# Megakernel of a recurrent layer and a mixture of experts: the low-rank output weights are split at the end of the first expert pair, not in its middle

## Chip, cores and metric

The kernel runs on all 8 cores of one Trainium2 chip, the same program on each. The metric is the device time in microseconds of the slowest core.

## The reference, cut to what matters

An input of 2 x 2048 x 256 goes through two residual blocks. The first is a gated linear recurrence over the sequence. The second, which the change touches, is a mixture of experts with low-rank parts. For each of F = 8 experts (width I = 176, K = 8 slots of rank R = 8):

```
def _fused_linear(x, W, qa, qb, scale, w):
    out = x @ W.T
    a = jnp.einsum('th,krh->tkr', x, qa)
    b = jnp.einsum('tkr,khr->tkh', a, qb)
    mix = jnp.einsum('tkh,tk->th', b, w)
    return out + scale[None, :] * mix

def expert(muW, gW, gqa, gqb, gs, uW, uqa, uqb, us, dW, dqa, dqb, ds, w):
    xe = x + w @ muW.T
    gate = jax.nn.silu(_fused_linear(xe, gW, gqa, gqb, gs, w))
    up = _fused_linear(xe, uW, uqa, uqb, us, w)
    return _fused_linear(gate * up, dW, dqa, dqb, ds, w)
```

The experts' outputs are summed with the router's weights, a shared expert is added, and the result is normalised and added to the input. The low-rank output weights of this case are `dqb`, scaled by `ds`: the second low-rank matrix of the down projection of all experts.

## The kernel before

Each core has 512 tokens as its own. After the recurrence, TensorE turns the normalised tokens into columns, the router's weights are found, and the experts are worked off in four pairs (p = 0 to 3). A pair's hidden width is cut into three blocks (j = 0, 1, 2 with 128, 128 and 96 rows); q = 3p + j numbers the blocks.

Precision: matrix products are made from a high and a low part of each operand (hi + lo), three matmuls for one. So every weight goes through a preparation before TensorE may use it. Weights are cut into 47 chunks of up to 128 x 512 (list `chunks`, from L253 on). A chunk n passes these stations:
- SyncE loads it into buffer n % 6 of `raw` (L374 to L380). It waits first until chunk n - 6 is done. Loads are issued strictly in the order of n.
- A "scaled" chunk is multiplied on VectorE with the "scale" chunk behind it (`chunk_scale`, L1064). The scale chunk's buffer is then free.
- ScalarE copies it into the high part (`chunk_high`, L1329).
- GpSimd subtracts: raw minus high is the low part (`chunk_low`, L1596). That frees the buffer, except for gate and up weights: there the difference goes back into the buffer, and ScalarE makes the 16-bit low part of it (`chunk_half`, L1339), and that frees the buffer.

The chunks from the middle of the work on: 22 (down projection's low-rank input weights, dqa, of pair 1), 23 and 24 (qb of pair 1 and its scale), 25 to 28 (dqb for pairs 0 and 1, its scale, dqb for pairs 2 and 3, its scale: the low-rank output weights, 128 x 512 each), 29 to 32 (gate and up weights of pair 2: two of 512 and two of 448 columns), 33 and 34 (down weights of pair 2), 35 (dqa), 36 and 37 (qb and its scale), then the same for pair 3.

Which chunks are prepared when is written out in the list `PART_ENDS` (L335): it cuts the chunks from 22 on into parts, and `part_of(p, q)` (L337) is the part in place q = 0, 1, 2 of pair p. The same places hold on three engines, each of which works strictly in the order of its own queue:
- VectorE in pair p (L1226 to L1242): the multiplies of blocks 0 and 1 with their scalar rows (`scaled`, L1079); scalings of part 0; the gate times up products (`hidden`, L1087) of blocks 0 and 1; scalings of part 1; `scaled` and `hidden` of block 2; the low-rank multiplies of pair p + 1 (L1093, L1096); the multiply behind the low-rank down product (lr_d, L1101); scalings of part 2.
- ScalarE (L1520 to L1548): for p over 0, the half copies of part 2 of pair p - 1 and the highs of part 0; the silu of blocks 0 and 1; (p = 0: highs of part 0;) the hidden high parts of blocks 0 and 1 (hid_hi); half copies of part 0, highs of part 1; silu and hid_hi of block 2; the scalar rows and low-rank high parts of pair p + 1; half copies of part 1, highs of part 2; the high part of lr_d (lr_hi).
- GpSimd (L1676 to L1689): lows of part 0; hid_lo of blocks 0 and 1; lows of part 1; hid_lo of block 2; low-rank low parts of pair p + 1; lows of part 2; the low part of lr_d (lr_lo).

TensorE in pair p (L757 to L790): scalar rows of block 0 into bank_r (`srep`, L578); gate products of blocks 0 and 1; up products; `srep(q + 1)` at L768, which waits until VectorE has multiplied block 0 with the rows in bank_r (L1079); the low-rank part of up; for p over 0 the low-rank output product of pair p - 1 (`low_rank_out`, L773, waits for lr_lo and, for the first one, at L693 for all chunks up to the dqb ones); block 2; the low-rank input of pair p + 1 (L780, waits for all of pair p + 1's chunks); the down products of pair p, which wait for the three hid_lo; the low-rank down product (L782), which VectorE's lr_d waits for.

All matmuls have the helper's line L389 in the profile, all ScalarE instructions L1256, all GpSimd ones L1556; they are told apart by their tiles.

Of the kernel before, what the change touches and what calls it, by code (L numbers as in the profile page):

```python
# [48 lines left out]
def build(nc, A):  # L49

    ctx = ExitStack()
    with ctx:
# [231 lines left out]
        ENDS = {}  # L284
# [47 lines left out]
                    range(ENDS["down0"], ENDS[0])]  # L332
        LATER = range(ENDS[0], ENDS[0] + NRAW)

        PART_ENDS = [LATER[-1] + 1, ENDS[1], ENDS["dqb"]] + [ENDS["dqb"] + 3 * (i + 1) for i in range(6)]  # L335

        def part_of(p, q):  # L337
            i = 3 * p + q
            return range(PART_ENDS[i], PART_ENDS[i + 1]) if i + 1 < len(PART_ENDS) else range(0)

# [1455 lines left out]
```

How the kernel before makes its waits and increments, by code:

```python
        def wait(eng, s, value):  # L232
            if value > 0:
                eng.wait_ge(s, value)
# [12 lines left out]
            def after(self, k):  # L248
                self.eng.wait_ge(self.sem, k)
# [72 lines left out]
        def wait_in(eng, n):  # L322
            eng.wait_ge(chunk_in[n % NRAW], 16 * (n // NRAW + 1))
# [20 lines left out]
        @block.sync  # L344
# [14 lines left out]
            def load_mask_chunk(j):
                src, n = mask_chunks[j]
                if j >= NMASK:
                    sp.wait_ge(mask_full, mask_chunks[j - NMASK][1] + 1)
                sp.dma_start(mask_raw[j % NMASK][:, 0:src.shape[-1]], src).then_inc(mask_chunk_in[j % NMASK], 16)
            for j in range(NMASK):
                load_mask_chunk(j)
            for i in range(2, SLABS):
                sp.wait_ge(xn_ready, i - 1)
                load_x(i)
            for dst, name in ((inv_i, "inv"), (expert_row, "expert_row"), (w_out, "w_out"), (router, "w_router"),
                              (b_out, "b_out"), (keep, "keep")):
                sp.dma_start(whole(dst), A[name]).then_inc(later_in, 16)
            for n, (src, cols, *_) in enumerate(chunks):
                if n == NRAW:
                    for j in range(NMASK, len(mask_chunks)):
                        load_mask_chunk(j)
                if n >= NRAW:
                    sp.wait_ge(chunk_done[n % NRAW], n // NRAW)
                sp.dma_start(raw_of(n), src).then_inc(chunk_in[n % NRAW], 16)
            for h in range(2):
                sp.wait_ge(final_ready, h + 1)
```

## Time and profile before

| what | value |
|---|---|
| median of 3 runs | 284.72 us |
| the three runs | 285.42, 284.72, 273.5 us |
| the profiled execution | 273.5 us |
| its span on the slowest core (core 2) | 271.6 us |
| TensorE matmul busy | 199.5 us (73%) |
| VectorE busy | 171.6 us (63%) |
| ScalarE busy | 125.7 us (46%) |
| GpSimd busy | 147.8 us (54%) |

The span runs from the first to the last instruction of one core; the execution's own time is taken around it. PE is TensorE, PEld its weight load, DVE VectorE, ACT ScalarE, POOL GpSimd, SP SyncE. The expert pairs take the stretch from about 165 us to 264 us of the span: pair 0 until about 191, pair 1 until about 216, pair 2 until about 241.

### The profile page before, as it was taken

How to read it: one execution, taken by the hardware profiler on the slowest of the kernel's cores; microseconds unless marked ns; L12 is line 12 of the kernel's file. 1: busy time of each engine (PE TensorE's matmuls, PEld its weight loads, DVE VectorE, ACT ScalarE, POOL GpSimd, SP SyncE). 2: the span in 40 equal slices, each digit the busy share in tenths (PEclk: the TensorE clock that was granted, in tenths of full speed). 3: DMA queues.
4: the chain of work that ended last, by engine and by line, in shares of the span. 5: the costliest groups of instructions: out<-in, count | busy, mean ns of one | idle time of the engine just before them, and what ended most of it. 6: DMA issues, size and time to landing. Idle time of an engine off the chain costs nothing. (4 is left out here: it accounts for less than half of the span.)

```text
span 271.6 us, 2961 instructions; the slowest of 8 cores (268.9 to 271.6 us)
## 1 busy us (share of the span) xinstructions
PE 199.5 (73%) x959; PEld 130.5 (48%) x959; DVE 171.6 (63%) x351; ACT 125.7 (46%) x218; POOL 147.8 (54%) x135
## 2 busy tenths in 40 slices
PE   0589911691091772079987889999999999999990
PEld 0555411450060522044444556768666856776780
DVE  0578996999999999999968751361234114313235
ACT  1227669642937892060146949254633364302200
POOL 1150062388785258959767748489645866520412
PEclk9999995599589589558999999999999999999997
DMA  5968300004042212010320500723206030000002
GB/s 124 262 213 193 120 0 0 0 4 145 0 144 78 69 31 71 0 41 0 106 68 15 187 4 3 246 84 120 92 9 198 0 94 0 0 2 0 0 2 77
DMA packets 13905, 19.03 MB, mean 70 GB/s; under 512 B 2241, under 2 KB 10050, under 8 KB 13890
## 3 DMA queue, kind: packets, MB, share of 16 engines
q1 hardware_dynamic: 13170, 18.70, 23.2%
q10 hardware_dynamic: 720, 0.13, 0.4%
q8 instruction: 8, 0.13, 0.2%
q14 instruction: 7, 0.06, 0.1%
HBM read 18.31 MB, written 0.52 MB: 69 GB/s over the span
## 5 line engine op out<-in xcount | busy, mean ns | idle before, releaser
L1556 POOL TENSOR_TENSOR hid_lo<-tmp,hid_hi 128x512 fp32r<-128x512 f32 (+1 forms) x15 | 20.5, 1375 | 28.4 <-ACT hid_hi L1256 28.4
L1079 DVE TENSOR_TENSOR tmp<-tmp,bank_r 128x512 f32<-128x512 f32 (+1 forms) x12 | 8.2, 686 | 36.4 <-ACT tmp L1256 28.7
L389 PE MATMUL bank_yy<-late 128*64 128x256 f32 (+2 forms) x96 | 13.6, 354 | 20.6 <-ACT mask_main L1256 12.4
L389 PEld LDWEIGHTS bank_yy<-late 128*64 128x64 f32 x96 | 10.4, 165 | 25.2 <-issue 24.6
L1256 ACT ACTIVATE hid_hi<-tmp 128x512 fp32r<-128x512 f32 (+1 forms) x15 | 9.3, 632 | 26.3 <-DVE tmp L1087 26.3
L1556 POOL TENSOR_TENSOR raw<-raw,gu_hi 128x512 f32<-128x512 f32 (+1 forms) x16 | 20.4, 1300 | 1.4 <-ACT gu_hi L1256 1.4
L407 PE MATMUL bank_yy<-ident,late 128*128 128x128 f32 x32 | 7.8, 424 | 13.6 <-DVE late L819 13.6
L1556 POOL TENSOR_TENSOR var_eps<-mv,powers 128x2 f32<-128x2 f32 (+1 forms) x10 | 3.3, 330 | 26.2 <-DVE mv L807 26.2
L1256 ACT ACTIVATE late<-bank_yy 16x256 f32<-16x256 f32 (+2 forms) x16 | 9.2, 574 | 17.6 <-POOL mask_rest L1556 12.4
L389 PE MATMUL bank_u<-idle_w 128*128 128x512 f16 x57 | 15.5, 419 | 1.6 <-POOL rs L1556 1.6
L1101 DVE TENSOR_TENSOR lr_d<-bank_d,wrep 128x512 f32<-128x512 f32 x4 | 2.8, 692 | 20.5 <-PE bank_d L389 20.5
L1256 ACT ACTIVATE gu_hi<-raw 128x512 fp32r<-128x512 f32 (+1 forms) x16 | 8.9, 595 | 14.3 <-DMA raw<-in_w_gu 14.3
L407 PEld LDWEIGHTS bank_yy<-ident,late 128*128 128x128 f32 x32 | 6.6, 229 | 16.0 <-DVE late L819 15.7
L389 PE MATMUL bank_yy<-down_hi,hid_hi 128*128 128x256 f32 (+1 forms) x48 | 13.6, 284 | 0.3 <-POOL hid_lo L1556 0.3
L389 PE MATMUL bank_yy<-b_out,one_row 1*128 1x256 f32 x8 | 3.7, 646 | 13.4 <-ACT mask_rest L1256 13.4
L389 PE MATMUL bank_yy<-down_lo,hid_hi 128*128 128x256 f32 (+1 forms) x48 | 13.6, 282 | 0.0
L389 PE MATMUL bank_yy<-down_hi,hid_lo 128*128 128x256 f32 (+1 forms) x48 | 13.6, 282 | 0.0
L1256 ACT ACTIVATE acts<-acts 128x512 f32<-128x512 f32 (+1 forms) x16 | 11.0, 725 | 2.6 <-DVE acts L870 2.5
L1556 POOL TENSOR_TENSOR acts<-acts,late 128x512 f32<-128x512 f32 x2 | 3.4, 1696 | 15.9 <-DVE late L871 15.9
L389 PE MATMUL bank_g<-x_hi,gu_hi 128*128 128x512 f32 (+1 forms) x24 | 12.0, 499 | 0.0
L1260 ACT ACT_TABLE_LOAD x8 | 10.3, 1283 | 3.6 <-issue 3.4
L1556 POOL TENSOR_TENSOR mask_main<-late,mask_main 16x256 fp32r<-16x256 f32 x8 | 7.3, 910 | 7.9 <-ACT mask_main L1256 7.5
(329 smaller groups left out, 719.2 us busy)
## 6 DMA issues: line engine op xcount, KB each, us to landing
late<-in_x SPq DMA_DIRECT2D x4, 512.0 KB, 7.4
late<-in_w_gu SPq DMA_DIRECT2D x8, 256.0 KB, 3.2
raw<-in_w_gu SPq DMA_DIRECT2D x8, 256.0 KB, 2.8
late<-in_w_gu SPq DMA_DIRECT2D x8, 224.0 KB, 3.6
raw<-in_w_gu SPq DMA_DIRECT2D x8, 224.0 KB, 2.8
raw<-in_w_down SPq DMA_DIRECT2D x4, 256.0 KB, 3.5
raw<-in_w_qb SPq DMA_DIRECT2D x4, 224.0 KB, 2.8
raw<-in_s_qb SPq DMA_DIRECT2D x4, 224.0 KB, 2.9
```

The source lines that it names most:

```text
L389: return nc.tensor.matmul(out, lhs, rhs, start=start, stop=stop, skip_group_check=True)
L407: return nc.tensor.transpose(out, src, ident[:, :])
L1079: tt(t[0:m, :], t[0:m, :], bank_r[0:m, :], ALU.mult).then_inc(srep_taken, 1)
L1101: tt(lr_d, bank_d[:, :], wrep[p % 2], ALU.mult).then_inc(lrd_done, 1)
L1256: return nc.scalar.activation(out, src, f, **kw)
L1260: nc.scalar.preload_act_table_set(name)
L1556: return nc.gpsimd.tensor_tensor(out, a, b_, op)
```

## The change

One entry of the list of part ends:

```
-        PART_ENDS = [LATER[-1] + 1, ENDS[1], ENDS["dqb"]] + [ENDS["dqb"] + 3 * (i + 1) for i in range(6)]
+        PART_ENDS = [LATER[-1] + 1, ENDS[1], ENDS[1]] + [ENDS["dqb"] + 3 * (i + 1) for i in range(6)]
```

In numbers, the ends were 22, 25, 29, 32, 35, ... and are 22, 25, 25, 32, 35, ... So part 1 of pair 0, which was chunks 25 to 28, is empty, and part 2 of pair 0, which was chunks 29 to 31, is chunks 25 to 31. All other parts stay. The order of the loads on SyncE stays, too, as it goes by the number of the chunk; the buffers (n % 6) stay. On VectorE the two scalings of 25 and 27 (and the freeing of 26 and 28) move from behind the `hidden` of block 1 to behind lr_d; on ScalarE the two high copies from behind the hid_hi of block 1 to behind the low-rank high parts of pair 1, ahead of the highs of 29 to 31 and of lr_hi; on GpSimd the two subtractions from between the hid_lo of blocks 1 and 2 to behind the low-rank low parts of pair 1, ahead of the lows of 29 to 31 and of lr_lo. TensorE's instructions and waits are the same.

## Rows read from the trace of the kernel before

**Rows 1.** The page: the span, and busy time of TensorE.
```profile
span 271.6 us, 2961 instructions; the slowest of 8 cores (268.9 to 271.6 us)
...
PE 199.5 (73%) x959; PEld 130.5 (48%) x959; DVE 171.6 (63%) x351; ACT 125.7 (46%) x218; POOL 147.8 (54%) x135
```

**Rows 2.** Windows, core 2: length, busy (instructions) by engine, clock, DMA.
```profile
core 2: us, PE busy (x) PEld busy (x) DVE busy (x) ACT busy (x) POOL busy (x), PEclk, DMA share, GB/s
...
184.25:184.65 0.40, 0.06 (x2) 0.08 (x1) 0.09 (x1) 0.40 (x1) 0.20 (x1) 1.00 0.87 330
184.65:198.37 13.72, 13.72 (x79) 10.07 (x79) 1.98 (x3) 6.74 (x14) 10.50 (x9) 1.00 0.24 74
198.37:231.10 32.73, 32.73 (x178) 22.88 (x176) 9.95 (x17) 14.74 (x28) 21.27 (x18) 1.00 0.21 62
```

**Rows 3.** Chain of waits in order of time: start, us, what.
```profile
177.40 3.31 POOL hid_lo L1556 x2
180.71 2.50 POOL dqb_lo L1556 x2
183.21 1.25 POOL hid_lo L1556
...
198.37 0.23 PE bank_r L389
```

**Rows 4.** All waits of TensorE, 175 to 262 us: total, times, longest.
```profile
PE bank_yy L389 <- POOL hid_lo L1556: 0.3, 1, 0.3
```

**Rows 5.** Timeline of VectorE: start, us, operation, [idle before <- releaser].
```profile
177.17 0.69 DVE L1069 TENSOR_TENSOR raw<-raw 128x512 f32<-128x512 f32 x1
...
177.97 1.59 DVE L1069 TENSOR_TENSOR raw<-raw 128x512 f32<-128x512 f32 x1
...
191.28 0.69 DVE L1101 TENSOR_TENSOR lr_d<-bank_d,wrep 128x512 f32<-128x512 f32 x1 [6.03 <-PE bank_d L389]
196.06 0.69 DVE L1079 TENSOR_TENSOR tmp<-tmp,bank_r 128x512 f32<-128x512 f32 x1 [4.08 <-ACT tmp L1256]
```

**Rows 6.** Timeline of TensorE.
```profile
190.84 0.40 PE L389 MATMUL bank_d<-hid_hi,dqa_lo 96*128 96x512 f32 x1
...
198.02 0.58 PE L389 MATMUL bank_r<-stack,select 128*128 128x512 f32 x1
```

**Rows 7.** Timeline of GpSimd.
```profile
180.66 2.55 POOL L1556 TENSOR_TENSOR dqb_lo<-raw,dqb_hi 128x512 fp32r<-128x512 f32 x2
...
187.31 3.65 POOL L1556 TENSOR_TENSOR raw<-raw,gu_hi 128x512 f32<-128x512 f32 x3
192.71 1.29 POOL L1556 TENSOR_TENSOR lr_lo<-lr_d,lr_hi 128x512 fp32r<-128x512 f32 x1 [1.76 <-ACT lr_hi L1256]
```

**Rows 8.** Timeline of ScalarE.
```profile
192.00 0.63 ACT L1256 ACTIVATE lr_hi<-lr_d 128x512 fp32r<-128x512 f32 x1 [4.58 <-DVE lr_d L1101]
192.54 1.60 ACT L1256 ACTIVATE gu_lo<-raw 128x512 f16<-128x512 f32 x3
194.05 0.56 ACT L1256 ACTIVATE gu_hi<-raw 128x448 fp32r<-128x448 f32 x1
...
195.43 0.60 ACT L1256 ACTIVATE tmp<-bank_g 128x512 f32<-128x512 f32 x1
```

**Rows 9.** Loads of weight chunks (L380), 180 to 200 us: time to landing.
```profile
DMA to landing us min/median/max: 2.3/2.6/3.7
```

**Rows 10.** Windows of cores 3 and 5 around an idle time of TensorE.
```profile
95.96:99.19 3.23, 0.00 (x1) 0.00 (x0) 2.97 (x3) 3.19 (x8) 2.55 (x3) 1.00 0.28 75
99.19:102.60 3.41, 3.19 (x16) 2.85 (x16) 3.38 (x3) 1.64 (x5) 3.33 (x3) 0.50 0.41 133
...
98.39:101.58 3.19, 0.00 (x0) 0.00 (x0) 2.93 (x3) 3.15 (x8) 2.51 (x3) 1.00 0.27 52
101.58:105.00 3.42, 3.15 (x16) 2.85 (x16) 3.39 (x3) 1.68 (x5) 3.34 (x3) 0.50 0.57 155
```

**Rows 11.** Windows of core 0 around its idle time.
```profile
98.79:100.79 2.00, 0.00 (x0) 0.03 (x1) 1.97 (x3) 1.94 (x6) 2.00 (x2) 1.00 0.61 157
100.79:102.51 1.72, 1.72 (x16) 1.48 (x16) 1.72 (x2) 1.44 (x4) 1.72 (x2) 1.00 0.82 212
```

**Rows 12.** Spans of the cores, with mean granted clock.
```profile
core 2: 271.6 us, clock 0.899
...
core 6: 271.4 us, clock 0.882
core 7: 271.5 us, clock 0.876
```

## The prediction

> **What bounds the kernel now.** I read the page's busy shares first, then the chain of waits in order of time, then TensorE's own waits, then the timeline of each engine around the edit, and last the granted clock. The page shows the slowest core at 271.6 us with TensorE busy 73% of it [rows 1]; the profiled execution took 273.5 us, so 1.9 us lie around its span. An average over stages says little here. In the stage that the edit touches (from 162 us on) TensorE is full: the windows show no idle time from 184.65 to 198.37 and none from 198.37 to 231.10, at a granted clock of 1.00 [rows 2]. So there a delay counts only if TensorE meets it, and then it counts in full: nothing later gives it back.
>
> The chain of waits is the trap. At the end of the first pair it runs over GpSimd: 3.31 us for two low parts of the hidden rows, 2.50 us for the two low parts of the low-rank output weights (dqb), 1.25 us for the third hidden part [rows 3]. This reads as if the dqb parts cost 2.5 us. But TensorE's own waits list one wait there, 0.3 us in all [rows 4], and the window from 184.25 to 184.65 shows it busy for 0.06 of 0.40, an idle time of 0.34 us [rows 2]. Until 184.25 it worked on the low-rank input of pair 1, whatever GpSimd did.
>
> **What goes.** Chunks 25 to 28 leave the middle of pair 0: on VectorE two scalings (0.69 and 1.59 us), on ScalarE two copies, on GpSimd two subtractions (2.55 us). The third hidden part on GpSimd then starts when ScalarE's copy is there, well before 183.2. The wait of 0.34 us goes; the next thing to hold TensorE is its own queue. Gain: 0.34 us, and the end of the low-rank down product moves from 190.84 + 0.40 = 191.24 to 190.90 [rows 6].
>
> At this place a rule of the Trainium skill can be weighed. The second scaling took 1.59 us against 0.69 for the first, of the same shape [rows 5]: it began at 177.97 while GpSimd worked on hidden parts, and those took 3.31 for two against 2.55 for the two dqb ones [rows 3, 7]. The Trainium skill, "SBUF — State Buffer", section "Who interferes with whom", says that a VectorE instruction with two SBUF inputs and a GpSimd one that reads SBUF exclude each other, and the later one waits for the whole of the other. By durations alone the relief on GpSimd is 2.5 us, by the rule about 3.3; the sum is the same by both, because TensorE takes only 0.34 of it. It matters for an upper bound below.
>
> **What is added at the new place.** All seven chunks 25 to 31 now form the last part of pair 0. The order in each queue is fixed: VectorE scales behind its low-rank multiply (lr_d); ScalarE makes the high copies of 25, 27, 29, 30, 31, then lr_hi, then (pair 1) the half copies of 29, 30, 31, the highs of 32, 33, 34, and only then the silu of pair 1's first gate; GpSimd makes the five low parts, then lr_lo. In the profile before, the first scaled chunk needed none of lr_d; now it stands behind it, and lr_d waits for TensorE until 191.24. All times below are on the clock of the profiled core.
> - VectorE: lr_d starts 0.04 after TensorE [rows 5, 6], so 190.94 to 191.63; the scaling of 25 follows, to 192.2.
> - ScalarE copies it (0.63 as lr_hi [rows 8], 0.03 behind) to 192.9. GpSimd starts 0.08 later, at 192.97, as lr_lo did behind lr_hi [rows 7, 8]. In the profile before it had done the three pair-2 parts by 191.0 [rows 7]; this idle time, in which it worked before, is what the move throws away.
> - GpSimd: five subtractions. Three took 3.65 (the same three) and two dqb ones 2.55 [rows 7], together some 6.15: until 199.1.
> - The load of chunk 31 goes into chunk 25's buffer, so SyncE issues it only at 194.3, when GpSimd is through with 25. It lands 2.6 later in the median of this stretch (2.3 to 3.7) [rows 9], at 196.9, its high copy is there at 197.5, and GpSimd comes to it at 198.0. Hidden by 0.5; at 3.7 it would be late by 0.6.
> - ScalarE: the half copy of 31 starts at 199.15. Before, the last of the three half copies started at 193.58 (three take 1.60 from 192.54, the last 0.56 of it), and the silu at 195.43, 1.85 later [rows 8]. The silu comes at 201.0 in place of 195.43.
> - VectorE's multiply of that gate started 0.63 after the silu did (196.06) and took 0.69 [rows 5, 8]: done at 202.3. TensorE needs it before the scalar rows of the next block may overwrite bank_r, L768.
> - TensorE: that matmul stands at 198.37 in the chain [rows 3], its start at 198.02 lies under the one before [rows 6]. With the gain it would be at 198.03; it starts at about 202.4. TensorE idles for 4.4 us, a net shift of 4.0 to 4.2. I take 4.1.
> The first output of the low-rank product (L773) waits for lr_lo: GpSimd is through with it at 199.1 + 1.3 = 200.4, before TensorE resumes. Pair 2's weights are due eight microseconds after the stall, and their copies hang on the same shifted instructions, so they keep their distance. The supply is late once.
> Bounds of this shift: 3.5 (ScalarE's and GpSimd's handoffs a little shorter), and 5.5. The upper end is a load of 3.7 us (+0.6), or the second scaling falling under the first dqb subtraction: by the row it then takes 1.59 in place of 0.69 [rows 5], which delays the second low part by up to 1.0.
>
> **The clock.** TensorE idled for about 3.4 us on four cores near 100 us, and on each of the four the granted clock fell to 0.50, that is from 2.4 to 1.2 GHz, at the end of the idle time or within 0.7 us behind it: on core 3 after 3.23 idle, on core 5 after 3.19, and it then stayed at 0.50 for 3.41 and 3.42 us while TensorE worked [rows 10]; a fifth core, idle for 2.8, fell 1.1 us behind it. Idle times of 1.8 to 2.2 us (three cores) left it at 1.00, one is shown [rows 11]. An idle time of 4.4 us on every core is nearer to the former. Most cores then spend some 3.2 us of work at half clock, and lose half of that: 1.6 us. From 0 (as core 0) to 3.4 (two such stretches in a row). The slowest core decides, and three of them lie within 0.2 of each other [rows 12], so I take 1.6.
>
> **The sum.** 4.1 + 1.6 = 5.7 us. On the profiled execution: 273.5 + 5.7 = 279.2. The three runs shown are 273.5, 284.72 and 285.42; the profiled one is the lowest, and the median lies 11 us above it. Nothing in the trace says that the change alters that distance, so I put the sum on the median: 284.72 + 5.7 = 290.4. That is 2.1% of the profiled time and 2.0% of the median.
>
> **The rivals.**
> - *Shift without a fall of the clock.* The idle time ends before the clock falls, as on core 0. For it: dense work stands on both sides. Against: four of four at 3.4 us. +4.1: 277.6, or 288.8 on the median; 1.5%, no measurable change.
> - *The queues absorb it (the other side: not slower).* ScalarE stands idle for 4.58 us before lr_hi, GpSimd for 1.76 before lr_lo [rows 7, 8], so there is room for two more copies and subtractions. If that holds, only the 0.34 is left: 273.2, or 284.4. It decides at one point: the silu must start 202.4 - 198.03 = 4.4 us earlier than I worked out, at 196.6, hence the last low part must be done by 194.7. But all five now begin at 192.97 and need 6.15. The idle time lies ahead of lr_d, and nothing that was moved can use it.
> - *The chain is right and the relief is large.* If the whole 2.5 us on GpSimd reached TensorE, and the rest were absorbed, the time were 271.0 (282.2 on the median). The 0.34 speaks against it.
> - *Late load.* Chunk 31 lands at the long end, or the scaling is blocked: 5.5 + 1.6 to 3.4, +7.1 to +8.9: 280.6 to 282.4, or 291.8 to 293.6 on the median.
>
> **How the numbers follow.** Shift with a fall of the clock: 70%, its own range +4.6 to +7.5, of which somewhat over half lies above 2%. Without a fall: 14%. Absorbed: 7%. Large relief: 2%. Late load: 7%. A measurement of this kernel can tell about 2% from no change, some 5.5 us. Above it: 0.42 from the likeliest case and 0.07 from the late load, 0.49. Faster by over 2%: 0.01, rounded up to 0.02 for what I have not seen. The rest, 0.49, is within 2%. The range reaches from the profiled run's level with the smaller sums (273.5 + 2.5 to 3 = 276) to the median's with the large ones (284.72 + 8.3 = 293): it must hold both levels, since the runs shown do.
>
> **What would show it.** In the changed profile: TensorE's wait for the third hidden part of pair 0 gone; VectorE's two 128x512 scalings right behind lr_d, both near 0.69; five GpSimd subtractions in one run from about 193; ScalarE's waits in front of the high copy and the half copy of 31; a silu at about 201; a wait of TensorE on VectorE's multiply (L1079) of 4 to 5 us ahead of bank_r; a granted clock of 0.50 for about 3.4 us around 202. Pairs 2 and 3 as before, moved. Wrong would be: no wait of TensorE at bank_r (then the absorbing rival), a wait at the low-rank output product instead, or an idle time under 3 us.

## The result, and the profile after

The changed kernel is slower: the ratio to the kernel before is 1.0256, with a 95% interval of 1.0216 to 1.0296. Over 12 runs its median is 286.91 us (279.87 to 290.13); over 14 runs taken beside them the kernel before has a median of 274.75 us (273.5 to 285.42). In many executions of either kernel (nine of these 12, six of these 14) two or more of the cores run at a lower clock, so ratios are taken among the undisturbed runs, and the rows below come from cores whose granted clock was 1.00 from the start of the experts to the place in question; core 7 is such a core in the profile of the changed kernel.

Waits of TensorE on core 7, 170 to 250 us (engine, line, for whom: total, times, longest). The wait of [rows 4] for hid_lo is gone, and this one is new:

```profile
PE bank_r L389 <- DVE tmp L1079: 4.2, 1, 4.2
```

Windows of core 7, with the columns of [rows 2]:

```profile
158.94:195.69 36.75, 36.75 (x203) 26.04 (x203) 9.38 (x17) 16.79 (x32) 20.95 (x19) 1.00 0.26 79
...
195.69:197.81 2.12, 0.00 (x1) 0.00 (x0) 0.00 (x0) 1.97 (x5) 2.12 (x2) 1.00 0.49 142
197.81:199.89 2.08, 0.00 (x0) 0.00 (x0) 0.69 (x1) 1.79 (x4) 2.08 (x3) 0.50 0.80 227
199.89:204.63 4.74, 4.74 (x18) 3.46 (x19) 2.51 (x4) 1.11 (x2) 1.47 (x3) 0.50 0.02 6
204.63:206.00 1.37, 1.37 (x10) 1.07 (x9) 0.06 (x1) 1.37 (x4) 1.37 (x2) 1.00 0.00 0
```

TensorE is full up to 195.69, idle for 4.20 us, and then works at a clock of 0.50 until 204.63. In the idle time GpSimd is busy throughout and ScalarE for 3.76 us (1.97 + 1.79). The timelines of core 7 show how it comes about (start, duration, what, idle time before it). TensorE and VectorE, which answer to [rows 5, 6]; this core runs 2.7 us ahead of the one in [rows 5, 6]:

```profile
188.16 0.40 PE L389 MATMUL bank_d<-hid_hi,dqa_lo 96*128 96x512 f32 x1
...
188.60 0.69 DVE L1101 TENSOR_TENSOR lr_d<-bank_d,wrep 128x512 f32<-128x512 f32 x1 [5.71 <-PE bank_d L389]
189.21 0.68 DVE L1069 TENSOR_TENSOR raw<-raw 128x512 f32<-128x512 f32 x1
...
190.00 0.69 DVE L1069 TENSOR_TENSOR raw<-raw 128x512 f32<-128x512 f32 x1
...
199.15 0.69 DVE L1079 TENSOR_TENSOR tmp<-tmp,bank_r 128x512 f32<-128x512 f32 x1 [8.33 <-ACT tmp L1256]
...
199.89 0.79 PE L389 MATMUL bank_r<-stack,select 128*128 128x512 f32 x1 [4.20 <-DVE tmp L1079]
```

GpSimd, which answers to [rows 7]:

```profile
175.29 2.53 POOL L1556 TENSOR_TENSOR hid_lo<-tmp,hid_hi 128x512 fp32r<-128x512 f32 x2 [1.64 <-ACT hid_hi L1256]
...
190.63 2.53 POOL L1556 TENSOR_TENSOR dqb_lo<-raw,dqb_hi 128x512 fp32r<-128x512 f32 x2 [5.40 <-ACT dqb_hi L1256]
193.13 3.60 POOL L1556 TENSOR_TENSOR raw<-raw,gu_hi 128x512 f32<-128x512 f32 x3
```

ScalarE, which answers to [rows 8]:

```profile
189.92 0.63 ACT L1256 ACTIVATE dqb_hi<-raw 128x512 fp32r<-128x512 f32 x1 [6.37 <-DVE raw L1069]
...
194.47 0.58 ACT L1256 ACTIVATE gu_hi<-raw 128x448 fp32r<-128x448 f32 x1 [2.07 <-DMA raw<-in_w_gu]
194.96 0.61 ACT L1256 ACTIVATE lr_hi<-lr_d 128x512 fp32r<-128x512 f32 x1
195.48 1.14 ACT L1256 ACTIVATE gu_lo<-raw 128x512 f16<-128x512 f32 x2
196.76 0.58 ACT L1256 ACTIVATE gu_lo<-raw 128x448 f16<-128x448 f32 x1 [0.15 <-POOL raw L1556]
...
198.54 0.57 ACT L1256 ACTIVATE tmp<-bank_g 128x512 f32<-128x512 f32 x1
```

What the reader is to see: VectorE scales right behind lr_d. GpSimd stood idle for 5.40 us before the first dqb subtraction, in time in which it worked before. From 190.63 to 196.73 it makes five low parts without a break, and 0.03 us behind the last one ScalarE makes the third half copy, for which it waited 0.15. The silu follows at 198.54, the multiply at 199.15, TensorE at 199.89. ScalarE's wait for chunk 31's load (2.07 us) lies beside GpSimd's run: its high copy was there at 195.05, GpSimd came to it at about 195.6.

One measure serves for all kernels below: the stretch from TensorE's first low-rank matmul behind the turned routing weights (161.05 on core 2 of the kernel before, behind its idle time of 0.65) to the end of the core's span. It leaves out all that precedes the experts. On cores with an undisturbed clock, in us:

| kernel | cores | stretch | TensorE's wait at bank_r | ratio (95%) |
|---|---|---|---|---|
| before | 8 | 110.6 to 111.2 | none | |
| changed | 4 | 116.3 to 117.2 | 4.2 | 1.0256 (1.0216 to 1.0296) |
| e1_fill18 | 4 | 114.5 to 114.6 | 0.3 and 18 fillers | 1.0158 (1.0072 to 1.0244) |
| e2_scale_early | 4 | 110.1 to 110.3 | none | 0.9979 (0.993 to 1.0028) |
| e3_gate_first | 8 | 113.2 to 113.6 | 1.1 to 1.3, and 1.7 at bank_d | 1.0122 (1.0047 to 1.0196) |
| e5_delay_only | 8 | 116.5 to 117.5 | 4.3 | 1.0247 (1.0198 to 1.0296) |
| e6_fill9 | 6 | 114.5 to 114.7, one 116.0 | 2.3 and 9 fillers | none |
| e7_no_dqb_low | 8 | 110.3 to 110.9, one 111.8 | none, on one core 0.4 | 0.9986 (0.996 to 1.0012) |
| e8_after_again | 8 | 117.0 to 117.6 | 4.2 to 4.4 | 1.0222 (1.0167 to 1.0277) |
| e9_half_again | 4 | 114.6 to 114.9 | 3.0 | none |
| e10_scale_again | 6 | 110.0 to 110.1 | none | 0.9991 (0.9963 to 1.0019) |

### The profile page after: what moved, and what is told of

It is laid out like the page before. It is cut to its first block, busy times and chain, and to the rows that moved or that the text cites. A ratio compares the mean times of both kernels' runs of the same rounds, so it can differ in the third digit from the quotient of the medians.

```text
span 283.6 us, 2961 instructions; the slowest of 8 cores (275.2 to 283.6 us)
## 1 busy us (share of the span) xinstructions
PE 214.0 (75%) x959; PEld 141.5 (50%) x959; DVE 170.5 (60%) x351; ACT 126.2 (44%) x218; POOL 146.4 (52%) x135
## 4 chain that ended last, share of the span: by engine, by line
PE 49%; DVE 26%; ACT 9%; DMA 5%; POOL 4%; issue 4%; SPq 0%; DVEq 0%; ACTq 0%; POOLq 0%
PE bank_yy L389 14%; PE bank_u L389 13%; PE bank_g L389 9%; PE bank_d L389 5%; DMA late<-in_x 4%; PE bank_ab L389 4%; PE bank_r L389 3%; DVE extra L914 3%; DVE late L819 3%; ACT late L1256 2%; ACT acts L1256 2%; POOL extra L1556 2%; DVE late L831 1%; DVE late L826 1%; DVE bn L803 1%
## 5 line engine op out<-in xcount | busy, mean ns | idle before, releaser
L1556 POOL TENSOR_TENSOR hid_lo<-tmp,hid_hi 128x512 fp32r<-128x512 f32 (+1 forms) x15 | 19.6, 1318 | 33.0 <-ACT hid_hi L1256 33.0
L389 PE MATMUL bank_yy<-late 128*64 128x256 f32 (+2 forms) x96 | 16.4, 400 | 19.1 <-ACT mask_main L1256 11.4
L389 PEld LDWEIGHTS bank_yy<-late 128*64 128x64 f32 x96 | 12.8, 191 | 24.4 <-issue 23.7
L389 PE MATMUL bank_u<-idle_w 128*128 128x512 f16 x57 | 18.0, 478 | 0.0
L1556 POOL TENSOR_TENSOR var_eps<-mv,powers 128x2 f32<-128x2 f32 (+1 forms) x10 | 2.4, 240 | 27.0 <-DVE mv L807 27.0
L389 PE MATMUL bank_g<-x_hi,gu_hi 128*128 128x512 f32 (+1 forms) x24 | 12.8, 535 | 0.0
L1087 DVE TENSOR_TENSOR tmp<-tmp,bank_u 128x512 f32<-128x512 f32 (+1 forms) x9 | 6.2, 685 | 9.3 <-PE bank_u L389 4.9
```

Of the source, the lines that this page charges most:

```text
L389: return nc.tensor.matmul(out, lhs, rhs, start=start, stop=stop, skip_group_check=True)
L1087: tt(tmp[TMP[j]][0:m, :], tmp[TMP[j]][0:m, :], bank[0:m, :], ALU.mult).then_inc(hid_done, 1)
L1556: return nc.gpsimd.tensor_tensor(out, a, b_, op)
```

## The experiments

My theory after the result: the scalings stand behind lr_d, so GpSimd's run of five starts when it was over before; ScalarE's half copy of chunk 31 ends with that run; the silu of pair 1 stands behind it in ScalarE's queue; TensorE waits 4.2 us; and its clock, which falls in that wait, costs 2 to 2.6 us more. The rivals: the load of chunk 31 is what is late; five chunks are too much in one part wherever they begin; the wait only moves if it is relieved; the supply of pair 2 is late by itself; the clock has no part in it.

**e1_fill18: the clock.** Behind the second up product of pair 1:

```
+                if p == 1:
+                    pe.wait_ge(lrd_done, 1)
+                    for _ in range(18):
+                        mm(bank_d[:, :], idle_w[:, 0:P], idle_w[:, :], True, True)
                 srep(q + 1)
```

> The changed kernel with 18 idle matmuls (128x512, f16, into bank_d) in TensorE's wait ahead of the second scalar rows of pair 1, so that its clock has no reason to fall; the order of all other work is that of the changed kernel. My theory (4.2 us of waiting, and 2 to 2.6 us lost to the clock behind it): the wait stays, in fillers and a rest of about 0.3 us, the granted clock stays at 1.00, and the time is 3.9 us above before, a ratio of 1.014. Rival, the clock plays no part and the whole 7 us are waiting and later supply: 1.025, as without fillers.

The rest of the wait is 0.3 us and the clock stays up. Wait and windows of core 4, same columns (VectorE's multiply is L1083 in this kernel):

```profile
PE bank_r L389 <- DVE tmp L1083: 0.3, 1, 0.3
...
199.00:203.90 4.90, 4.58 (x22) 1.81 (x21) 0.69 (x1) 4.49 (x10) 4.90 (x5) 1.00 0.74 238
203.90:210.00 6.10, 6.10 (x36) 4.41 (x36) 2.57 (x5) 2.83 (x6) 4.03 (x5) 1.00 0.11 27
```

The stretch is 114.5 us: 3.9 more than before, and 2.6 less than most cores of e8_after_again. So 3.9 us of the loss are the late silu, and the rest is the clock. The ratio, 1.0158, has too wide an interval to say so alone; the stretches of four cores agree within 0.1.

**e2_scale_early: only VectorE's place undone.**

```
-                for n in part_of(p, 1):
+                for n in part_of(p, 1) if p else range(ENDS[1], ENDS["dqb"]):
                     chunk_scale(n)
...
-                for n in part_of(p, 2):
+                for n in part_of(p, 2) if p else ():
                     chunk_scale(n)
```

> The changed kernel, but VectorE scales the two low-rank output chunks at the old place, in the middle of pair 0; ScalarE's copies and GpSimd's subtractions stay at the end. My theory (what is thrown away is the time ahead of lr_d, which only VectorE's place behind lr_d closes): GpSimd works from about 187 on through all five low parts and is done by 193.6, the silu comes at its old time, TensorE has no wait at bank_r: ratio 0.998 to 1.001. Rival, five chunks instead of three in the last part are simply too much for GpSimd and ScalarE wherever they begin: 1.010 or more. Rival, the load of chunk 31 sets it: it would be issued at about 188.6 and also be early, 1.000.

No wait at bank_r is left. The timelines of GpSimd and ScalarE on core 2 show the same five subtractions, now from 186.97 on, and the silu:

```profile
177.03 3.30 POOL L1556 TENSOR_TENSOR hid_lo<-tmp,hid_hi 128x512 fp32r<-128x512 f32 x2 [0.88 <-ACT hid_hi L1256]
...
186.97 2.54 POOL L1556 TENSOR_TENSOR dqb_lo<-raw,dqb_hi 128x512 fp32r<-128x512 f32 x2
189.48 3.63 POOL L1556 TENSOR_TENSOR raw<-raw,gu_hi 128x512 f32<-128x512 f32 x3
...
195.14 0.58 ACT L1256 ACTIVATE tmp<-bank_g 128x512 f32<-128x512 f32 x1
```

They end at 193.1, and the silu comes at 195.1. Five chunks are not too much: they were late only because VectorE's two scalings waited for TensorE's low-rank down product.

**e3_gate_first: the silu ahead of the copies.** In pair 1 the two gates stand before the half copies of 29 to 31 and the highs of 32 to 34:

```
-                if p:
+                if p > 1:
                     halves_of(part_of(p - 1, 2))
                     highs_of(part_of(p, 0))
                 gate(0)
                 gate(1)
+                if p == 1:
+                    halves_of(part_of(p - 1, 2))
+                    highs_of(part_of(p, 0))
```

> The changed kernel, but in pair 1 ScalarE makes the silu of the first two gates before the half copies of chunks 29 to 31 and the highs of 32 to 34, not after them. My theory (TensorE waits for a silu that stands behind six copies in ScalarE's queue): the wait at bank_r shrinks from 4.2 to about 1.2 us, since the silu still stands behind the high of chunk 31 and lr_hi; the clock stays up; 0.9 us above before, ratio 1.003. Rival, the low-rank output product waits for its weights or for lr_lo and the wait only moves there: 1.010 or more.

The wait at bank_r shrank as expected, but the ratio is 1.0122: there is a second wait. Waits of TensorE on core 1 (GpSimd's helper is L1559 in this kernel):

```profile
PE bank_d L389 <- POOL qb_lo L1559: 1.7, 1, 1.7
PE bank_r L389 <- DVE tmp L1079: 1.2, 1, 1.2
```

and VectorE's timeline there:

```profile
203.53 0.86 DVE L1069 TENSOR_TENSOR raw<-raw 128x448 f32<-128x448 f32 x1 [2.73 <-DMA raw<-in_s_qb]
```

The scale of pair 2's qb (chunk 37) goes into chunk 31's buffer, so its load waits for the third half copy. TensorE, which is now early, meets it at the low-rank input of pair 2. My expectation for this kernel missed that. The load was issued 9.6 us behind lr_d here, where the half copies stand behind the gates, and it landed 14.0 us behind it. In the changed kernel it was issued 8.8 us behind lr_d and had landed by 11.9 (core 7), against 2.9 and 5.5 in the kernel before (core 2), and TensorE did not wait for it. So it is later there than before; whether TensorE would meet it there without the wait at bank_r is not shown.

**e4_half_moved and e9_half_again: the load of chunk 31 or GpSimd's run.** Chunks 25 and 26 stay, 27 and 28 move; 31 is then loaded early.

```
-        PART_ENDS = [LATER[-1] + 1, ENDS[1], ENDS[1]] + ...
+        PART_ENDS = [LATER[-1] + 1, ENDS[1], ENDS[1] + 2] + ...
```

> Only chunks 27 and 28 (the second half of the low-rank output weights and its scale) move to the end of pair 0; 25 and 26 stay in the middle. Chunk 31, whose buffer is that of chunk 25, is then loaded as early as before. My theory (GpSimd's run of subtractions behind the scaling sets the silu): four subtractions instead of five, the wait shrinks by 1.25 to about 2.9 us; 2.6 us above before and 0 to 2.5 for the clock, ratio 1.010 to 1.019. Rival, the late load of chunk 31 sets it: the wait all but goes, 1.000 to 1.003.

Its ratio was 1.0181 (1.0115 to 1.0247), where the load theory wanted 1.000 to 1.003. In its profile every core worked at a granted clock of 0.81 up to the wait, which was 1.9 us, against 3.3 and 3.4 us on the two cores of the changed kernel at the same clock (4 and 5). The same kernel once more:

> Only chunks 27 and 28 moved, once more, since the first profile of it showed no undisturbed core. My theory (the run of subtractions behind the scaling): with 25 made early, GpSimd's four subtractions end 1.25 us earlier than five, and TensorE's wait at bank_r is 2.9 to 3.0 us on undisturbed cores, in place of 4.2. Rival, the load of chunk 31: the wait is under 0.5 us. The clock may fall on most cores: ratio 1.012 to 1.020.

The wait was 2.98 us on all four undisturbed cores. TensorE's wait on core 1, and ScalarE's timeline there, which shows no wait for a load, and three for GpSimd:

```profile
PE bank_r L389 <- DVE tmp L1079: 3.0, 1, 3.0
...
190.06 1.60 ACT L1256 ACTIVATE gu_hi<-raw 128x512 fp32r<-128x512 f32 x3
...
192.80 0.63 ACT L1256 ACTIVATE gu_lo<-raw 128x512 f16<-128x512 f32 x1 [0.61 <-POOL raw L1556]
194.04 0.63 ACT L1256 ACTIVATE gu_lo<-raw 128x512 f16<-128x512 f32 x1 [0.61 <-POOL raw L1556]
195.15 0.58 ACT L1256 ACTIVATE gu_lo<-raw 128x448 f16<-128x448 f32 x1 [0.48 <-POOL raw L1556]
```

One subtraction fewer, 1.2 us less waiting. The run of subtractions sets the wait; the load does not.

**e5_delay_only: the late silu without the move.** The kernel before, with nine further copies on ScalarE in pair 1:

```
+                if p == 1:
+                    act.wait_ge(lrd_high, 1)
+                    for _ in range(9):
+                        link(fn(junk[:, :], lr_hi[:, :], ACT.Copy))
                 gate(0)
```

> The kernel before, nothing moved, but nine further copies (128x512, to a tile that nobody reads) on ScalarE ahead of the silu of pair 1's first gate, which puts that silu about 5.8 us later. My theory (the change costs what the late silu costs, and the clock behind it, and nothing else): TensorE waits 4 to 4.4 us at bank_r, its clock falls and stays at 0.50 for up to 6.8 us, and the time is that of the changed kernel, a ratio of 1.024 to 1.028. Rival, a good part of the changed kernel's 7 us comes from later loads and a later supply of pair 2: then this one stays at 1.012 to 1.018.

It waits 4.3 us and costs what the change costs, 1.0247, with GpSimd idle throughout the wait and no load late. Waits and windows of TensorE on core 2 (the helpers' lines are shifted by 1 to 5):

```profile
PE bank_r L390 <- DVE tmp L1080: 4.3, 1, 4.3
PE bank_yy L390 <- POOL hid_lo L1561: 0.3, 1, 0.3
```

```profile
198.98:203.27 4.29, 0.00 (x1) 0.00 (x1) 0.69 (x1) 3.84 (x7) 0.00 (x0) 0.90 0.00 0
203.27:209.30 6.03, 6.03 (x23) 4.60 (x24) 2.57 (x5) 2.40 (x5) 1.70 (x2) 0.51 0.01 3
209.30:212.00 2.70, 2.70 (x15) 1.80 (x13) 0.00 (x0) 0.47 (x2) 2.70 (x3) 1.00 0.82 236
```

So the late silu is enough to explain the whole loss; the later supply adds nothing that can be seen in the time.

**e6_fill9: how much idle time.** As e1_fill18 with 9 fillers.

> The changed kernel with 9 idle matmuls at the start of TensorE's wait in place of 18: 1.9 us of fillers, then some 2.3 us idle. My theory (the fall comes of the idle time): with 2.3 us idle the clock stays up on most cores, as after the 1.8 to 2.2 us in the kernel before: 3.9 us above before, ratio 1.014 to 1.018. Rival, any wait of this size brings it down: 1.024.

The runs gave no ratio. In the profile, six cores are undisturbed; each idles for 2.3 us. Five keep the clock and have a stretch of 114.5 to 114.7, as with 18 fillers. On one, core 3, the clock fell 1.7 us after work had resumed, and it needed 116.0. Its windows, and those of core 0 as one of the five:

```profile
198.78:200.50 1.72, 1.72 (x10) 1.03 (x11) 0.69 (x1) 0.00 (x0) 1.09 (x2) 1.00 0.00 0
200.50:203.91 3.41, 3.41 (x16) 3.03 (x16) 1.88 (x4) 2.52 (x5) 1.97 (x2) 0.50 0.00 1
...
200.68:206.00 5.32, 5.32 (x31) 3.94 (x32) 2.57 (x5) 2.52 (x5) 3.25 (x4) 1.00 0.07 12
```

So after 2.3 us the fall came on one core of six; after 3.0 us (e9_half_again) and more it came on every undisturbed core.

**e7_no_dqb_low: was the chain of waits right?** The kernel before, its two dqb subtractions cut to two columns, and TensorE's low term read from the high parts, so that this kernel leaves out the low part of the low-rank output weights.

```
+                elif ENDS[1] <= n < ENDS["dqb"]:
+                    tt(lo[:, 0:2], raw_of(n)[:, 0:2], hi[:, 0:2].bitcast(F32), ALU.subtract).then_inc(...)
...
-                                  dqb_hi[:, p, :], dqb_lo[:, p, :], ...
+                                  dqb_hi[:, p, :], dqb_hi[:, p, :], ...
```

> The kernel before, without GpSimd's two subtractions that make the low parts of the low-rank output weights (two columns each are left, for the signal); TensorE reads the high parts in their place, so the last product's low term is not that of the reference. My theory (TensorE waits 0.34 us for what stands behind them, whatever the chain of waits says): 0.3 to 0.4 us less, ratio 0.998 to 1.000. Rival, the chain of waits is right and 2.5 us of GpSimd work go from the path: 0.991.

Without 2.5 us of work that the chain had put on the path, the time is 0.9986 (0.996 to 1.0012) of before, where 2.5 us would be 0.991. TensorE's wait of 0.34 us is gone on seven of eight cores; four of them have stretches 0.2 to 0.3 us under the shortest of before, and the middle of the eight is 0.2 us lower. On core 4 (111.8) the first scaling waited 0.6 us for the load of its scale and then took 1.37 us in place of 0.69, and TensorE waited 0.4 us at bank_r and 0.7 us for hid_lo. The chain named the right engine, but not the price.

**e8_after_again: the changed kernel on eight undisturbed cores.**

> The changed kernel once more, for a profile with as many undisturbed cores as possible beside the others of this call. Expected: a wait of 4.2 us at bank_r on each core, a granted clock of 0.50 for 6.8 us behind it, ratio 1.022 to 1.030. If the half clock lasts 3.4 us on some cores and 6.8 on others, the ratio is set by the latter.

Waits of 4.2 to 4.4 us on all eight, and a clock of 0.50 for 6.8 us in all, where [rows 10] show 3.4. Windows of core 2:

```profile
199.05:203.25 4.20, 0.00 (x1) 0.01 (x1) 0.69 (x1) 3.79 (x8) 4.20 (x4) 0.92 0.65 198
203.25:206.25 3.00, 3.00 (x10) 1.72 (x11) 0.79 (x2) 0.00 (x0) 1.06 (x2) 0.50 0.02 5
206.25:209.58 3.33, 3.33 (x16) 3.01 (x16) 1.78 (x4) 2.52 (x5) 2.00 (x2) 0.53 0.02 2
209.58:212.00 2.42, 2.42 (x12) 1.62 (x11) 0.00 (x0) 0.26 (x1) 2.42 (x3) 1.00 0.92 256
```

**e10_scale_again: the version that should lead.**

> VectorE's two scalings at the old place and the rest at the end, once more, as the version that should be ahead of both kernels: TensorE without any wait between 162 and 255 us, 0.3 to 0.4 us less than before on each undisturbed core, ratio 0.998 to 1.000, so not to be told from no change by the runs' times. If the load of chunk 31 or GpSimd's longer run matters after all, a wait at bank_r would show and the ratio would be over 1.002.

0.9991 (0.9963 to 1.0019), with e2_scale_early 0.9979: six cores at 110.0 to 110.1 us, 0.5 less than the shortest of before and a little more than the 0.3 to 0.4 expected. The cores' stretches show a gain; the runs' times can't tell it from none. Set against the same kernel before, it stands some 2.5% ahead of the changed one.

## Why the prediction was right or wrong

- *TensorE is full, so a delay counts in full.* Right. In e1_fill18, where the clock stayed up, the stretch to the end of the span is 3.9 us longer than before: the wait of 4.2 us less the 0.3 gained in pair 0.
- *The relief in pair 0 is worth 0.34 us, not 2.5.* Right. The wait is gone; by the middle core's stretch e7_no_dqb_low gained 0.2 us and the two runs of the early scaling 0.4 and 0.6.
- *VectorE and GpSimd exclude each other.* Two hidden parts took 2.53 us where no scaling fell among them (changed kernel), and 3.31 and 3.30 where one did ([rows 3], e2_scale_early). This agrees with the rule on VectorE's two SBUF inputs in the Trainium skill, "SBUF — State Buffer", section "Who interferes with whom". As the prediction had it, none of it reached TensorE.
- *The chain of the delay.* Right, step by step: lr_d, scaling at 0.6 behind it, five subtractions in 6.1 us (6.15 forecast), silu 1.8 behind the last half copy, TensorE's wait 4.20 us (4.4 forecast). The shift was 3.9 us by e1_fill18, where 4.1 was taken, from bounds of 3.5 and 5.5. The high copy of 31 was hidden by 0.5 us, as worked out. e2 shows the link from VectorE's place, e9 that from the run of subtractions, e3 that from ScalarE's copies to the silu, and e5 that from the silu to TensorE's wait and the whole loss.
- *"The supply is late once."* Right for the time of this kernel, wrong as a reason. The loads of 35 to 37 hang on the half copies of 29 to 31, not on the shifted silu. In the changed kernel the last of them was issued 8.8 us behind lr_d in place of 2.9, and TensorE did not wait for it. In e3_gate_first, where it was issued at 9.6 and TensorE came earlier, it cost 1.7 us.
- *The clock: the step that was mis-sized.* The fall was forecast, and came on every undisturbed core. But I took one stretch of 3.4 us at 0.50, from [rows 10], and it was 6.8 us on 19 of 20 cores (the four of the changed kernel's profile, e5_delay_only and e8_after_again), of which 4.6 to 6.5 us fell on working time. The term was 1.8 to 2.7 us by the stretches above (116.3 to 117.2 against 114.5), and 2.5 to 3.1 on the cores of e8_after_again, most of them near 2.6, against 1.6 forecast. My upper bound of 3.4 held it, the value taken did not. With it the sum is 3.9 + 2.6 = 6.5 us against 5.7, and the ratio of 1.0256 is some 7.0 us of 274 (5.9 to 8.1 by its interval).
- *The place of the sum: the step that failed.* I added it to the median of the three runs shown, 284.72, and forecast 290.4. That median didn't hold: over 14 runs it was 274.75. The sum belonged on the profiled execution, from whose rows it came: 279.2, where the lowest three of the changed kernel's twelve runs were 279.87, 281.14 and 282.0. The forecast of 290.4 was 3.5 us above the measured median of 286.91, and against the newly measured median of before it would mean a slowdown of 5.7%, over twice the true one. That it came so near to 286.91 is luck: the two measured medians stand 12.2 us apart, over twice my sum of 5.7, where the ratio is worth some 7.0, and I had worked out nothing that would set them further apart. The range of 276 to 293 held the median because it is 17 us wide, three times the sum. "Nothing in the trace says that the change alters that distance" was true and no reason: nothing in the trace said either that this median would hold.
- *The chances.* 0.49 for slower by over 2% and as much for within 2% was the outcome of a sum that stood at 2.1%, with the clock's term at 1.6 us; with 2.6 it would have stood at 2.5%. The two-stretch case was named, but as a bound only.

## What to carry to other kernels

Before work is moved to a later place in fixed queues, look at what the new place waits for: here two scalings of 0.69 us were set behind a product of the engine that bounds the kernel, and all that hung on them lost the idle time in which it used to run for nothing. In these runs a wait of TensorE of 3.0 us or more also brought its clock down, and so cost more than its length: after 4.2 us some 2.6 us more. Matmuls whose result nobody reads, put into the wait, took that second part away: 18 of them on all four undisturbed cores, 9 on five of six. And a price worked out from one execution belongs on that execution's time, not on a median of three.

## What was not expected of the hardware

How long the clock stayed at 0.50 went with the moment of its fall, and not with how hard TensorE worked behind it. After the wait of 3.0 us (e9_half_again, four cores) it fell 0.1 to 0.7 us after TensorE had resumed, and stayed down for 3.4 us. After 4.2 to 4.4 us of waiting (19 cores of the changed kernel, e5_delay_only and e8_after_again) it fell 0.3 to 2.3 us before work resumed, and stayed down for 6.8 us, though TensorE then worked without a break: 10 matmuls in the first 3.0 us on core 2 of e8_after_again. The twentieth core (core 6 of e5_delay_only) fell 1.0 us after resuming and was back after 3.4 us, as was core 3 of e6_fill9. For falls shortly before work resumes the rows give both: the two cores of [rows 10] fell 0.2 to 0.3 us before it and stayed down for 3.4 us, while core 6 of e9_half_again, whose clock had been at 0.81 until 184.5 us and at 1.00 since, fell 0.2 us before it and stayed down for 6.8 us. That the moment of the fall decides is read from these rows; no kernel was made that shifts it by itself. Core 1 of e9_half_again, from the start of its wait:

```profile
195.30:198.28 2.98, 0.00 (x1) 0.00 (x1) 0.69 (x1) 2.69 (x6) 2.98 (x3) 1.00 0.56 154
198.28:198.48 0.20, 0.20 (x1) 0.18 (x1) 0.00 (x0) 0.00 (x0) 0.20 (x1) 1.00 0.00 0
198.48:201.89 3.41, 3.41 (x14) 2.21 (x14) 1.55 (x3) 0.14 (x1) 0.86 (x2) 0.50 0.02 5
201.89:205.00 3.11, 3.11 (x19) 2.44 (x19) 1.02 (x3) 2.38 (x5) 2.54 (x2) 1.00 0.16 22
```
